# Cross-attention in pairs of units: scores on the two row halves, four masked variants of the keys, and one instruction for the maxima of two units

**Trace summary.** The page is one execution under the profiler, slowest core; times in us unless marked ns, Lnnn a source line. Parts: engine busy times, 40 slices in busy tenths (PEclk is TensorE's granted clock), DMA queues, the critical chain, the costliest instruction groups (busy, mean ns, idle before and its releaser), DMA issues. The chain is left out here.

```text
span 2929.7 us, 53328 instructions
## 1 busy us (share of the span) xinstructions
PE 2594.6 (89%) x17322; PEld 1893.6 (65%) x17323; DVE 1551.6 (53%) x3325; ACT 1258.8 (43%) x4594; POOL 865.3 (30%) x862
## 2 busy tenths in 40 slices
PE   5989878898988997999999999888988958999998
PEld 3555554454447885667776777644444427999998
DVE  5565656666664333454455445557767774333332
ACT  3343435656653222433243333446656643333332
POOL 2343432433332220221122112232322302333333
PEclk8989889999999998999999999989999977999999
DMA  4000000000000001000000000040000034777775
GB/s 170 0 0 0 0 12 22 11 11 21 11 1 1 0 0 33 1 0 0 0 0 0 0 0 0 4 150 16 8 8 16 0 119 142 198 197 198 197 198 146
DMA packets 75389, 138.50 MB, mean 47 GB/s; under 512 B 18656, under 2 KB 49120, under 8 KB 74816
## 3 DMA queue, kind: packets, MB, share of 16 engines
q1 hardware_dynamic: 59520, 110.42, 11.3%
q0 software_dynamic: 15808, 27.30, 5.0%
HBM read 119.74 MB, written 17.96 MB: 47 GB/s over the span
## 5 line engine op out<-in xcount | busy, mean ns | idle before, releaser
L648 ACT ACTIVATE l1a_probs<-l1a_score,l1a_negmax 128x144 f32<-128x144 f32 x512 | 187.1, 383 | 336.0 <-DVE l1a_negmax L783 336.0
L1529 PE MATMUL tile_h<-tile_rowsT,x_res 128*128 128x128 f32 x2272 | 266.4, 276 | 1.3 <-DVE tile_rowsT L1577 1.3
L1529 PEld LDWEIGHTS tile_h<-tile_rowsT,x_res 128*128 128x128 f32 x2272 | 260.9, 193 | 1.9 <-issue 1.9
L400 POOL TENSOR_TENSOR l1x_probs<-l1x_probs,l1x_rinv 128x512 f32<-128x512 f32 x128 | 133.1, 1040 | 301.6 <-DVE l1x_rinv L797 301.6
L1566 ACT ACTIVATE tile_hid_high<-tile_h 128x512 fp32r<-128x512 f32 x142 | 84.8, 597 | 319.3 <-PE tile_h L1529 319.3
L648 ACT ACTIVATE l1x_probs<-l1x_score,l1x_negmax 128x128 f32<-128x128 f32 x512 | 180.5, 375 | 93.2 <-DVE l1x_negmax L783 93.2
L648 ACT ACTIVATE l0x_probs<-l0x_score,l0x_negmax 128x128 f32<-128x128 f32 x512 | 180.5, 375 | 90.2 <-DVE l0x_negmax L783 90.0
L398 POOL TENSOR_TENSOR l1a_mem_probs<-l1a_probs,l1a_rinv 128x64 f32<-128x64 f32 x128 | 37.4, 292 | 612.2 <-DVE l1a_rinv L799 612.0
L400 POOL TENSOR_TENSOR l0x_probs<-l0x_probs,l0x_rinv 128x512 f32<-128x512 f32 x128 | 132.4, 1039 | 280.1 <-DVE l0x_rinv L799 280.1
L1496 POOL DMA_INDIRECT out<-tile_res,moe_put x71 | 113.0, 1592 | 270.6 <-DVE tile_res L1597 267.7
L1542 PE MATMUL tile_y<-moe_w_high,tile_hid_high 128*128 x568 | 166.2, 293 | 0.0
(11 more groups left out here) (314 smaller groups left out, 7041.1 us busy)
## 6 DMA issues: line engine op xcount, KB each, us to landing
x_res<-in_moe_w SPq DMA_DIRECT2D x71, 1024.0 KB, 5.2
moe_w<-in_moe_w POOLq DMA_DIRECT2D x8, 1024.0 KB, 18.1
l0x_ctx<-in_ctx SPq DMA_DIRECT2D x8, 512.0 KB, 3.9
l1x_ctx<-in_ctx SPq DMA_DIRECT2D x8, 512.0 KB, 4.0
out<-x_res SPq DMA_DIRECT2D x1, 4096.0 KB, 13.7
moe_table<-route_xn SPq DMA_DIRECT2D x1, 4096.0 KB, 15.5
x_res<-in_x SPq DMA_DIRECT2D x1, 3584.0 KB, 16.4
l0x_mask_words<-in_key_mask SPq DMA_DIRECT2D x8, 256.0 KB, 4.1
```

The lines of the kernel that those rows point to most:

```text
L400: nc.gpsimd.tensor_tensor(own, own, by.broadcast_to([P, UH, P]), ALU.mult).then_inc(normed, 1)
L648: nc.scalar.activation(probs[:, s % held, n, :], score[s % ring][:, n, 0:keys], ACT.Exp, bias=negmax[:, s % held, n:n + 1], accum_out=rsum ...
L1529: mm = nc.tensor.matmul(h_ps[half][:, f * P:(f + 1) * P], w1[:, k % 2, c, at:at + P], rowsT[:, k % 2, c, :], start=(c == 0), stop=(c == DC ...
```

**Starting point.**

| what | value |
|---|---|
| time, median of 3 runs | 2937.31 us (2933.57 to 2941.28) |
| profiled execution, its own time | 2931.5 us |
| its span | 2929.7 us |
| TensorE busy in the span | 89% |
| first cross-attention layer (l0x), 430 to 900 us: TensorE, VectorE, ScalarE, GpSimd busy | 410.4, 298.3, 277.7, 160.6 us of 470 |
| second one (l1x), 1905 to 2375 us: the same | 408.6, 326.9, 278.4, 142.1 us of 470 |
| granted TensorE clock in these two stretches | 0.98 and 0.96 of full speed |
| masked copies of the keys, one copy of 512 columns | VectorE 744 ns (64 in a layer), ScalarE 703 ns (64 in a layer) |
| idle time of VectorE before the maxima of l0x, until the scores came | 67.7 us |
| idle time of ScalarE before the exponentials of l0x, until the maxima came | 90.0 us |

**Reference program.**

```python
N, S, E, H = (4, 512, 256, 16)
D = E // H
v = (values @ Wv.T).reshape(n, -1, H, D)
k = (keys @ Wk.T).reshape(n, -1, H, D)
q = (query @ Wq.T).reshape(n, q_len, H, D)
energy = jnp.einsum('nqhd,nkhd->nhqk', q, k) / jnp.sqrt(jnp.float32(D))
energy = jnp.where(mask == 0, jnp.float32(-1e+20), energy)
attn = jax.nn.softmax(energy, axis=-1)
out = jnp.einsum('nhqk,nkhd->nqhd', attn, v).reshape(n, q_len, E)
return out @ Wo.T + bo
...
x = x + _L0_xattn_ref(ctx_1024, ctx_1024, _layernorm(x, axis=-1), mask_Bx1x1xS2_if1, ...)
...
x = x + _L1_xattn_ref(_layernorm(x, axis=-1), ctx_1024, ctx_1024, mask_BxSxS2_bf0, ...)
```

**Change tried.** Two units that follow each other now form a pair. Heads are numbered so that the even unit of a pair has its features in rows 0 to 63 and the odd one in rows 64 to 127; a score matmul reads 64 rows, four masked copies of the keys are enough, and each unit's scores are two matmuls of 256 columns, issued alternately for the two halves. The maxima of a pair are one instruction over 1024 columns, and the inverse of the sums is taken for a pair. TensorE's program goes by pairs: the first turning of the pair two back, the scores of the pair, the second turning, and the weighing of the pair three back; four sets of turned probabilities are kept in SBUF in place of two.

```diff
@@ -192,7 +192,7 @@
     def unit_heads(u):

         if cross:
-            return [(lanes * (u // 2) + 2 * n + u % 2, u // 2, 0) for n in range(UH)]
+            return [(UH * u + n, u // 2, 64 * (u % 2)) for n in range(UH)]
         return [(UH * u + 2 * c + r, 2 * u + c, dh * r) for r in range(2) for c in range(2)]


...
@@ -207,6 +207,8 @@
     n_in, n_pv, n_out = 4, 2, 1
     ring = n_in // score_banks
     held = 4
+    turned_held = 4 if cross else 2
+    late = 2 if cross else 0
     turns = Banks(order, n_in)
     pv_turns = Banks([("oT", b, h) for b in range(G) for h in range(oparts)], n_pv)
     out_turns = Banks([("out", b) for b in range(G)], n_out)
...
@@ -225,10 +227,10 @@
         xn = sb("xn", [P, G, D])
         xT = sb("xT", [P, DC, TOK], F32R if split else F32)
         qT = sb("qT", [P, qc, TOK])
-        kT = sb("kT", [P, qc, lanes, G, keys] if cross else [P, qc, G, keys])
+        kT = sb("kT", [P, qc, UH, G, keys] if cross else [P, qc, G, keys])
         v = sb("v", [P, G, heads // 2, 4, dh] if cross else [P, G, heads, dh])
         probs = sb("probs", [P, held, UH, keys])
-        probsT = sb("probsT", [P, 2, UH, P])
+        probsT = sb("probsT", [P, turned_held, UH, P])
         negmax = sb("negmax", [P, held, UH])
         rsum = sb("rsum", [P, held, UH])
         rinv = sb("rinv", [P, held, UH])
...
@@ -255,12 +257,16 @@
             turn_q, turn_k = sb("turn_q", [P, qc, TOK]), sb("turn_k", [P, qc, TOK])
             cos_q, cos_k = sb("cos_q", [P, 2, TOK]), sb("cos_k", [P, 2, TOK])

-        score = [psum(f"score{i}", [P, UH, sp_]) for i in range(ring)]
+        if cross:
+            score_pairs = [psum(f"score{i}", [P, 2 * UH, sp_]) for i in range(ring // 2)]
+            score = [t[:, UH * i:UH * i + UH, :] for t in score_pairs for i in range(2)]
+        else:
+            score = [psum(f"score{i}", [P, UH, sp_])[:] for i in range(ring)]
         pT = psum("pT", [P, UH, P])
         pv = [psum(f"pv{i}", [P, 512]) for i in range(n_pv)]
         outs = [psum(f"outs{i}", [P, 512]) for i in range(n_out)]

-        halves = [t[:].rearrange("p h k -> p (h k)")[:, 512 * i:512 * i + 512] for t in score for i in range(score_banks)]
+        halves = [t.rearrange("p h k -> p (h k)")[:, 512 * i:512 * i + 512] for t in score for i in range(score_banks)]
         ins = halves

         xn_ready = sem("xn_ready")
...
@@ -488,13 +494,10 @@
                 bank = score[s % ring]
                 if s >= ring:
                     pe.wait_ge(probs_ready, (g * units + s - ring + 1) * UH)
+                if cross:
+                    nc.tensor.matmul(bank, core.ident16[:], mask_neg[:, b:b + 1, :].broadcast_to([P, UH, P]), start=True, stop=False)
+                    return
                 heads_here = unit_heads(u)
-                if cross:
-
-                    h, c, _ = heads_here[0]
-                    nc.tensor.matmul(bank[:], core.ident16[:], mask_neg[:, b:b + 1, :].broadcast_to([P, UH, P]), start=True, stop=False)
-                    nc.tensor.matmul(bank[:], qT[:, c, b * P:(b + 1) * P], kT[:, c, u % 2:lanes:2, b, :], start=False, stop=True).then_inc(score_full, 1)
-                    return
                 if memory:
                     for n in (0, 2):
                         nc.tensor.matmul(bank[:, n:n + 2, 0:keys], core.ident16[:], w["causal"][:].unsqueeze(1).broadcast_to([P, 2, keys]),
...
@@ -506,6 +509,20 @@
                                           start=rotary, stop=rotary or n % 2 == 1)
                 mm.then_inc(score_full, 1)

+            def score_pair(g, s):
+
+                b, u = divmod(s, per_window)
+                scores(g, s)
+                scores(g, s + 1)
+                for n in (0, 2):
+                    for half in range(2):
+                        _, c, row = unit_heads(u + half)[n]
+                        rows = slice(row, row + 64)
+                        mm = nc.tensor.matmul(score[(s + half) % ring][:, n:n + 2, :], qT[rows, c, b * P:(b + 1) * P], kT[rows, c, n:n + 2, b, :],
+                                              start=False, stop=(n == 2))
+                        if n:
+                            mm.then_inc(score_full, 1)
+
             def turn_probs(g, s):
                 pe.wait_ge(normed, g * units + s + 1)
                 if s >= 1:
...
@@ -534,18 +551,21 @@
                 tag = ("oT", b, part)
                 if s == 0:
                     drained(pe, [t for t in order if t[0] == "v"], g)
-                pe.wait_ge(probsT_ready, g * units + s + 1)
+                pe.wait_ge(probsT_ready, g * units + s + (2 if cross else 1))
                 bank = free(pe, tag, g) if nth == 0 else pv[pv_turns.bank(tag)]
                 if cross:
-                    c, odd = divmod(u, 2)
-                    for n, (h, _, _) in enumerate(unit_heads(u)):
-                        mm = nc.tensor.matmul(bank[32 * n:32 * n + 32, c * P:(c + 1) * P], v[:, b, h // 2, 2 * odd:2 * odd + 2, :].rearrange("p a e -> p (a e)"),
-                                              probsT[:, s % 2, n, :], start=(odd == 0), stop=(odd == 1))
+
+                    nth += 1
+                    c = u // 2
+                    for odd in range(2):
+                        for n in range(4):
+                            mm = nc.tensor.matmul(bank[32 * n:32 * n + 32, c * P:(c + 1) * P], v[:, b, 4 * c + n, 2 * odd:2 * odd + 2, :].rearrange("p a e -> p (a e)"),
+                                                  probsT[:, (s + n // 2) % turned_held, 2 * (n % 2) + odd, :], start=(odd == 0), stop=(odd == 1))
                 else:
                     cols = [slice((2 * nth + c) * P, (2 * nth + c + 1) * P) for c in range(2)]
                     for n in (0, 2, 1, 3):
                         h, _, row = unit_heads(u)[n]
-                        mm = nc.tensor.matmul(bank[row:row + dh, cols[n % 2]], v[:, b, h, :], probsT[:, s % 2, n, :],
+                        mm = nc.tensor.matmul(bank[row:row + dh, cols[n % 2]], v[:, b, h, :], probsT[:, s % turned_held, n, :],
                                               start=True, stop=True)
                 if nth == per_part - 1:
                     mm.then_inc(full_sem(tag), 1)
...
@@ -574,7 +594,33 @@
                     fold_memory()
                     pe.wait_ge(mem_out_ready, 1)

+            def paired_body(g, more):
+                for s in range(0, units + 6, 2):
+                    if 0 <= s - 4 < units:
+                        turn_probs(g, s - 4)
+                    if s < units:
+                        score_pair(g, s)
+                    if more and s == units + 2:
+                        queries(g + 1)
+                    if 0 <= s - 3 < units:
+                        turn_probs(g, s - 3)
+                    if s >= 6:
+                        weigh(g, s - 6)
+                    if more and s == units:
+                        transposes(g + 1)
+                    if more and s == units + 4:
+                        keys_of(g + 1)
+                    if window_at(s, 7) is not None:
+                        out_project(g, window_at(s, 7))
+                if more:
+                    values(g + 1, range(G // 2))
+                out_project(g, G - 1)
+                if more:
+                    values(g + 1, range(G // 2, G))
+
             def body(g, more):
+                if cross:
+                    return paired_body(g, more)
                 for s in range(units + 4):
                     if s < units:
                         scores(g, s)
...
@@ -636,7 +682,7 @@

                 for c in range(1, qc, 2):
                     src = filled(act, ("k", c), g).rearrange("p (b t) -> p b t", b=G)
-                    for n in range(lanes):
+                    for n in range(UH):
                         cp = nc.scalar.activation(kT[:, c, n, :, :], src, ACT.Copy, scale=w["lane"][:, n:n + 1])
                     cp.then_inc(drained_sem(("k", c)), 1)

...
@@ -778,25 +824,31 @@
                             continue
                         nc.vector.tensor_copy(v[:, b, h * hs:(h + 1) * hs, :], bank[:, 0:n].rearrange("p (h e) -> p h e", e=dh)).then_inc(drained_sem(("v", b, h)), 1)

+            def pair_maxima(g, s):
+                dve.wait_ge(score_full, g * units + s + 2)
+                at = negmax[:, s % held:s % held + 2, :].rearrange("p n h -> p (n h)")
+                nc.vector.tensor_reduce(at, score_pairs[s % ring // 2][:], AX.X, ALU.max, negate=True).then_inc(max_ready, 2)
+
             def maxima(g, s):
                 dve.wait_ge(score_full, g * units + s + 1)
                 nc.vector.tensor_reduce(negmax[:, s % held, :], score[s % ring][:, :, 0:keys], AX.X, ALU.max, negate=True).then_inc(max_ready, 1)

             def copy_probs(g, s):
                 dve.wait_ge(pT_full, g * units + s + 1)
-                nc.vector.tensor_copy(probsT[:, s % 2, :, :], pT[:]).then_inc(probsT_ready, 1)
-
-            def invert_sums(g, s):
```

(42 more changed lines are left out.)

**Forecast.** The prediction took a closed chain through VectorE, GpSimd and TensorE as the bound. About 4 us lost in the first layer and 20 us in the second gave 24 us slower: 2961 us, range 2895 to 3005.

**Outcome.** Run time went up by 4.2%.

The changed kernel took 3061.24 us (3060.99 to 3063.01, median of 4 runs) beside 2939.3 us for the kernel before: a ratio of 1.0421, interval 1.0407 to 1.0434, so about 122 us slower. Its profiled execution has a span of 3059.5 us.

A forecast was written before the change was run, and what follows sets the result against it.

The forecast's parts named there:

- the chain and its length: Mid-group, first layer: maxima, inverse, scaling, turning, masks and scores run in sequence, 4.75 us per pair against 3.94 or 4.43 before.
- its two-step inverse: Second layer: the second inverse instruction adds 0.35 us a round, 2 us a group.
- The row-half scores: TensorE's scores on row halves overlap only partly: estimated 1.1 us for a pair, 1.55 with both masks.
- the missing term, the clock: TensorE's granted clock in both layers: the prediction contains no term for its fall, so no time for it.
- what the halved key copies give back: At a group's end, the wait for masked key copies falls by an estimated 1.5 to 2.5 us; some 2.5 counted.
- what the chain costs at the full clock: Per group, first layer: six rounds lose 2 us, next group's normalisation 1 us; second layer: 2 us more.
- The rival way, 2867 us: Inverse and scaling don't hold up the turning; TensorE's work paces pairs at some 3.9 us: 2867 us; chance of faster 0.29.

**Why the prediction named the right side and a fifth of the size.**

The forecast was slower by 24 us (2961 us, 2895 to 3005); the kernel took 3061 us, 122 us more than before, outside the range.

**The main cause.** Two orders chosen for the pair close a chain. On TensorE the first turning of a pair stands ahead of the next pair's scores; on VectorE the paired inverse, on which GpSimd's scaling and so that turning depend, stands behind the next pair's maxima. A round is then maxima, inverse, scaling, turning, scores, one after the other. Changing only TensorE's order, with the turnings behind the scores and every instruction kept, brought the time from 3061 to 2928.6 us, just under the kernel before (2935.2 us beside it); taking maxima and inverse for each unit again brought it to 2894.8 us; taking only the inverse for each unit brought it to 2967.2 us. So with the chain opened nothing of the loss is left. The chain costs time directly, and by the idle time that it gives TensorE, in which the granted clock falls.

**Right: the chain and its length.** The prediction added up the parts to 4.75 us a round in the first layer, and 0.35 us more in the second for its two-step inverse. The trace has 4.80 and 5.14 us where the granted clock is 1.00. The row-half scores were put at 1.1 us for a pair; from the first score instruction to the turning behind it the trace has 1.06 us, against 2 x 0.85 us on full rows, so the halves overlap, by a factor of 1.6 and not 2. The Trainium skill ("TensorE: Matmul & The Clock Gate", Part 3: Packing small matmuls — row/col tiling) says that small matmuls placed on different tiles of the array run concurrently; the trace agrees in part, with that 1.6.

**Wrong: the missing term, the clock.** The prediction priced every instruction at the full clock and put the clock's cost at nothing; this is the step that failed most. The chain makes TensorE wait 1.49 us in a round of mid-group, and 4.18 us at the start of a group, and its granted clock fell: from 0.99 and 0.98 in the two layers to 0.90 and 0.86; the eight score instructions of a pair went from 1.13 to 2.08 us in such rounds, and a 4.80 us round became one of 6.07. With useless matmuls put into the idle time, and the chain left as it was, the clock was 0.97 and the kernel took 2999.6 us: at least 62 of the 122 us are the clock. With what is left of lowered clock between the groups of that run, and the 5 us that its added matmuls cost, the estimate is 78 us. The Trainium skill ("TensorE: Matmul & The Clock Gate", Part 1: The HAM clock gate) says that the throttled state is the default and activity lifts it; the run with added matmuls agrees, 62 us faster with more work.

**Mis-sized: what the halved key copies give back.** The prediction let them give back 2.5 us a group, 40 us in the 16 groups of the two layers. TensorE's wait for them was 10.0 us in a whole layer before, so 1.25 us a group, and that is all that went: 20 us were counted too many. The stretch from the end of a group's last maxima to the next group's first did not become shorter: 21.6 us before, and 23.3 us in the first layer and 23.7 in the second where the granted clock was 1.00.

**Right in size: what the chain costs at the full clock.** It was put at 3 us a group in the first layer and 5 us in the second, and with the shorter copies at 0.5 and 2.5. In the run with added matmuls a whole group, from its first maxima to the next group's, takes 57.0 and 58.9 us where the granted clock is 1.00 throughout, beside 54.4 and 54.7 before. That is 2.6 us more in the first layer, of which 0.6 is the added matmuls' own, and 4.2 in the second. With the 1.25 us of the copies added back, the chain and what goes with it cost an estimated 3.3 and 5.4 us. So the forecast of 24 us, the 20 us counted back too many, some 5 us for the chain and the 78 us of the clock add up to 127 us, where the two layers lost 125. Which part of the group holds the loss is less sure: 0.8 and 2.1 us lie before the end of the last maxima and the rest behind it, but the last maxima of a pair stand for two units, and so work that lay ahead of this cut now lies behind it. In the second layer TensorE is busy for 21.0 us of the stretch in place of 19.5.

**The rival way, 2867 us** if TensorE's work set the pace, was no fiction: with maxima and inverse for each unit the same row-half work runs at 3.66 us a pair in the first layer and 3.94 in the second, and the kernel takes 2894.8 us, faster than before by 1.4% (ratio 0.9858, 0.9842 to 0.9875). It stays 28 us short of that forecast, at a granted clock of 0.94 and 0.91 in the two layers; no run shows what it would take at the full clock.

**What to carry to other kernels.**

When work of several engines is merged into larger instructions, write down for each engine what stands behind what, and look for a cycle that passes through the waits of several engines: its round is the sum of its parts, however light each engine becomes. Here it ran through VectorE, GpSimd and TensorE, 4.80 us a pair, where the same work of TensorE without it took 3.66. One place in one engine's order can be worth more than the work saved (here 133 us for moving TensorE's turnings behind the scores). And where a change makes TensorE wait, price the matmuls around the wait at both of its clock levels, since here at least half of the loss was the clock.

**What the runs showed of the hardware that was not expected.**

- Adding matmuls made the kernel faster: with bf16 matmuls of 256 columns in its idle time (34 in the first gap of a group, 15 in the second, then 10 or 3 a round), the granted clock went from 0.90 and 0.86 to 0.97, and the time from 3061 to 2999.6 us.
- The lowered clock is not spread evenly: in the second layer the rounds of a group repeat as 8.5, 6.09, 5.14, 6.76, 5.14, 5.14 us, so single rounds run with their scores at 1.89 to 2.08 us between others at 1.13. In the round of 5.14 us before it and in the round of 6.76 us itself TensorE waited 1.22 and 1.83 us for the scaling.
- A maxima instruction over 1024 columns in two PSUM banks took 1.225 us, against 2 x 0.69 us for two of 512: the pairing saves only 0.15 us of VectorE's time a pair.
- The stretch between two groups, the same work each time, took 23.3 us at a granted clock of 1.00, 24.7 to 24.9 at 0.93 and 26.0 to 26.2 at 0.87 in the first layer (changed kernel, with and without the added matmuls).
